# Routed experts in two parts: one batch's token lists and tiles apart from those of the other three

## What was changed

The experts' work is split in two. The first part is batch 0 alone: its lists have a buffer of their own, with room for 1024 tokens per expert, and its table has 24 tiles (16 full, and one more per expert). The second part is batches 1 to 3, with room for 3072 tokens per expert and 56 tiles, so there are 80 tiles in all where there were 72. The table is made twice, in two shorter pieces. SyncE loads the tiles of the first part once its table and the 16 scatters of batch 0 are done, and those of the second part once the other 48 are. All of VectorE's and TensorE's routing still stands ahead of the first tile in their programs, and all 64 scatters stand ahead of the first result store in GpSimd's. GpSimd computes all eight rstds of the first norm ahead of the scatters, where it had computed two of them between the scatters of batches 0 and 1. The two buffers are cleared with three DMAs of 1024 rows per group of heads instead of two of 1280. In SBUF the routing's scratch tiles no longer share memory with the tiles of the experts' loop.

```diff
--- before.py
+++ after.py
@@ -39,10 +39,13 @@
 
 NE, FE = 8, 512
 HE = FE // P
-TILES = 2 * NT + NE
+
+FIRST = 2 * TB + NE
+TILES = FIRST + 2 * (NT - TB) + NE
 AHEAD = 8
-ZERO_ROWS = 1280
-XROWS = NG * 2 * ZERO_ROWS
+ZERO_ROWS = 1024
+ROOM = (N, (B - 1) * N)
+XROWS = (NG * ZERO_ROWS, 2 * NG * ZERO_ROWS)
 W1, B1, W2, B2 = 0, FE, FE + HE, 2 * FE + HE
 PK = B2 + C
 
@@ -148,7 +151,7 @@
         parts_dram = nc.dram_tensor("parts_dram", [2, 3, B * P, N], BF16, kind="Internal").ap()
         max_dram = nc.dram_tensor("max_dram", [NBUF, 2, 3, 32 * P], BF16, kind="Internal").ap()
 
-        xbuf = nc.dram_tensor("xbuf", [XROWS, C + 1], F32, kind="Internal").ap()
+        xbuf = [nc.dram_tensor(f"xbuf{i}", [XROWS[i], C + 1], F32, kind="Internal").ap() for i in range(2)]
 
         ybuf = nc.dram_tensor("ybuf", [2 * T + TILES * P, C], F32, kind="Internal").ap()
 
@@ -169,7 +172,7 @@
         aside = sb("aside", [P, TILES], U32)
         tri = sb("tri", [P, P])
         ones = sb("ones", [P, P])
-        base = sb("base", [P, B + 1, NE])
+        base = sb("base", [P, B + 2, NE])
         v8 = sb("v8", [P, NT, 8])
         pos = sb("pos", [P, 2, NT], U32)
         wpair = sb("wpair", [P, 3, NT])
@@ -220,6 +223,16 @@
         wg = sb("wg", [P, HID1], at=rt)
         w3 = sb("w3", [P, H1, C], at=rt)
         gu_b = sb("gu_b", [P, 2, H1], at=rt)
+        tab = sb("tab", [1, 2, TILES], I32, at=rt)
+        ex = ExitStack()
+        wst = sb("wst", [P, 4, PK], at=ex)
+        xt = sb("xt", [P, AHEAD, C + 1], at=ex)
+        xT = sb("xT", [P, 2, P], at=ex)
+        hid = sb("hid", [P, 2, HE, P], at=ex)
+        yb = sb("yb", [P, TILES, C], at=ex)
+        goes = sb("goes", [P, TILES], U32, at=ex)
+        beyond = sb("beyond", [P, 2], at=ex)
+
         ro = ExitStack()
         ocm = sb("ocm", [P, 2, 512], at=ro)
         y1 = sb("y1", [P, 2, 4, C], at=ro)
@@ -245,15 +258,6 @@
         jump = sb("jump", [1, TILES, NE - 1], at=ro)
         tabf = sb("tabf", [1, 2, TILES], at=ro)
         ro.close()
-        tab = sb("tab", [1, 2, TILES], I32, at=rt)
-        ex = ExitStack()
-        wst = sb("wst", [P, 4, PK], at=ex)
-        xt = sb("xt", [P, AHEAD, C + 1], at=ex)
-        xT = sb("xT", [P, 2, P], at=ex)
-        hid = sb("hid", [P, 2, HE, P], at=ex)
-        yb = sb("yb", [P, TILES, C], at=ex)
-        goes = sb("goes", [P, TILES], U32, at=ex)
-        beyond = sb("beyond", [P, 2], at=ex)
         ex.close()
         yg = sb("yg", [P, 2, 2, 4, C], at=rt)
         yin = sb("yin", [P, 2, 4, C], at=rt)
@@ -330,8 +334,8 @@
         (zeros_ready, x_zeroed, moe_const, bias_added, xs_ready) = sems("zeros_ready x_zeroed moe_const bias_added xs_ready")
         (oT_done, ocm_ready, proj_done, var_ready, rstd_ready, x1_ready, x1T_done, xc_ready, route_done) = \
             sems("oT_done ocm_ready proj_done var_ready rstd_ready x1_ready x1T_done xc_ready route_done")
-        (hot_ready, rank_done, pos_ready, x_scattered, tab_ready, gap_ready, e2_ready, bn_ready) = \
-            sems("hot_ready rank_done pos_ready x_scattered tab_ready gap_ready e2_ready bn_ready")
+        (hot_ready, rank_done, pos_ready, first_scattered, rest_scattered, tab_ready, gap_ready, e2_ready, bn_ready) = \
+            sems("hot_ready rank_done pos_ready first_scattered rest_scattered tab_ready gap_ready e2_ready bn_ready")
         (wst_ready, x_turned, xT_ready, up_done, relu_done, down_done, y_ready, y_stored) = \
             sems("wst_ready x_turned xT_ready up_done relu_done down_done y_ready y_stored")
         xt_loaded = [sem(f"xt_loaded{i}") for i in range(AHEAD)]
@@ -560,8 +564,9 @@
 
             def clear(g):
 
-                for i in range(2):
-                    to = xbuf[bass.ds(g * (2 * ZERO_ROWS) + i * ZERO_ROWS, ZERO_ROWS), :]
+                for i in range(3):
+                    to = xbuf[1][bass.ds(g * (2 * ZERO_ROWS) + i * ZERO_ROWS, ZERO_ROWS), :] if i < 2 else \
+                        xbuf[0][bass.ds(g * ZERO_ROWS, ZERO_ROWS), :]
                     sp.dma_start(to.rearrange("(r p) c -> p r c", p=P),
                                  zeros[:].unsqueeze(1).broadcast_to([P, ZERO_ROWS // P, C + 1])).then_inc(x_zeroed, 16)
 
@@ -604,17 +609,23 @@
                              (w3[:], d["w3_w"]), (gu_b[:], d["gu_b"])):
                 sp.dma_start(dst, src).then_inc(mid_loaded, 16)
 
-            def load_tile(it, k):
-                row = sp.value_load(tab[0:1, 1, bass.ds(it * AHEAD + k, 1)], min_val=0, max_val=XROWS - P)
-                sp.dma_start(xt[:, k, :], xbuf[bass.ds(row, P), :]).then_inc(xt_loaded[k], 16)
+            def load_tile(it, k, part):
+                row = sp.value_load(tab[0:1, 1, bass.ds(it * AHEAD + k, 1)], min_val=0, max_val=XROWS[part] - P)
+                sp.dma_start(xt[:, k, :], xbuf[part][bass.ds(row, P), :]).then_inc(xt_loaded[k], 16)
             sp.wait_ge(tab_ready, 1)
-            sp.wait_ge(x_scattered, 16 * 2 * NT)
+            sp.wait_ge(first_scattered, 16 * 2 * TB)
             for k in range(AHEAD):
-                load_tile(0, k)
-            with sp.Fori(0, TILES // AHEAD - 1) as it:
+                load_tile(0, k, 0)
+            with sp.Fori(0, FIRST // AHEAD - 1) as it:
                 for k in range(AHEAD):
                     sp.wait_ge(y_ready, it * AHEAD + k + 1)
-                    load_tile(it + 1, k)
+                    load_tile(it + 1, k, 0)
+            sp.wait_ge(tab_ready, 2)
+            sp.wait_ge(rest_scattered, 16 * 2 * (NT - TB))
+            with sp.Fori(FIRST // AHEAD - 1, TILES // AHEAD - 1) as it:
+                for k in range(AHEAD):
+                    sp.wait_ge(y_ready, it * AHEAD + k + 1)
+                    load_tile(it + 1, k, 1)
 
             sp.wait_ge(y_stored, 16 * TILES)
             for n in range(NS):
@@ -784,17 +795,17 @@
                 for t in range(b * TB, (b + 1) * TB):
                     for j in range(2):
                         to = bass.IndirectOffsetOnAxis(ap=pos[:, j, t:t + 1], axis=0)
-                        pool.indirect_dma_start(xbuf, to, xs[:, j, t, :], None).then_inc(x_scattered, 16)
+                        if b == 0:
+                            pool.indirect_dma_start(xbuf[0], to, xs[:, j, t, :], None).then_inc(first_scattered, 16)
+                        else:
+                            pool.indirect_dma_start(xbuf[1], to, xs[:, j, t, :], None).then_inc(rest_scattered, 16)
             pool.wait_ge(ring_used, ALL_USES)
             pool.wait_ge(moe_const, 2)
             ch.link(pool.tensor_copy(xs[:, :, :, C].bitcast(U32), target[:]))
-            for b in range(3):
-                for h in range(2):
-                    first_rstd(2 * b + h)
-            pool.wait_ge(x_zeroed, 16 * 2 * NG)
+            for n in range(NS):
+                first_rstd(n)
+            pool.wait_ge(x_zeroed, 16 * 3 * NG)
             scatter(0)
-            for h in range(2):
-                first_rstd(6 + h)
             for b in range(1, B):
                 scatter(b)
 
@@ -1694,7 +1705,8 @@
             ch.link(dve.memset(up[:], 1.0))
             ch.link(dve.tensor_tensor_scan(up[:], up[:], up[:], 0.0, ALU.mult, ALU.add))
             ch.link(dve.tensor_scalar(up128[:], up[:, 0:32], float(P), float(-P), ALU.mult, ALU.add))
-            ch.link(dve.tensor_scalar(base[:, 0, :], iota8[:], float(T), None, ALU.mult))
+            for i in range(2):
+                ch.link(dve.tensor_scalar(base[:, 2 * i, :], iota8[:], float(ROOM[i]), None, ALU.mult))
 
             def first_stats(n):
                 h = n % 2
@@ -1725,8 +1737,9 @@
             def places(b):
                 dve.wait_ge(rank_done, b + 1)
                 got = PS[:, 6 + b % 2, TB * NE:(2 * TB + 1) * NE].rearrange("p (t e) -> p t e", e=NE)
-                dve.tensor_tensor(base[:, b + 1, :], got[:, TB, :], base[:, b, :], ALU.add)
-                ch.link(dve.tensor_tensor(rank[:], got[:, 0:TB, :], base[:, b:b + 1, :].broadcast_to([P, TB, NE]), ALU.add))
+                at = b + 1 if b else 0
+                dve.tensor_tensor(base[:, at + 1, :], got[:, TB, :], base[:, at, :], ALU.add)
+                ch.link(dve.tensor_tensor(rank[:], got[:, 0:TB, :], base[:, at:at + 1, :].broadcast_to([P, TB, NE]), ALU.add))
                 ch.link(dve.tensor_tensor(place[:], hot[:, b % 2, :, :, :],
                                           rank[:].unsqueeze(1).broadcast_to([P, 2, TB, NE]), ALU.mult))
                 ch.link(dve.tensor_reduce(posf[:], place[:], AX.X, ALU.add))
@@ -1736,6 +1749,28 @@
             def stats_of(b):
                 for h in range(2):
                     first_stats(2 * b + h)
+            def table(part):
+
+                i0, i1 = (FIRST, TILES) if part else (0, FIRST)
+                n, first, end = i1 - i0, 2 * part, B + 1 if part else 1
+                past_n, jump_n, tabf_n, up_n = past[:, 0:n, :], jump[:, 0:n, :], tabf[:, :, 0:n], up[:, 0:n]
```

(38 more changed lines are left out.)

## What the kernel has to compute

```python
# x: (4, 1024, 128); each block is x = _layernorm(x + block(x))
x = _layernorm(x + _L0_attn_ref(x, ...))     # attention, 16 heads of 8
x = _layernorm(x + _L0_ffn_ref(x, ...))      # experts, below
x = _layernorm(x + _L1_attn_ref(x, ...))     # diagonal state space + gated MLP
x = _layernorm(x + _L1_ffn_ref(x, ...))      # two layers of windowed attention + MLP

def _L0_ffn_ref(x, W_router, b_router, W1, b1, W2, b2):   # 8 experts, D_FF 512
    flat_x = x.reshape(-1, D)                             # 4096 tokens x 128
    logits = flat_x @ W_router + b_router
    top_vals, top_idx = jax.lax.top_k(logits, TOP_K)      # TOP_K = 2
    ...
    router_weights = jax.nn.softmax(sparse_logits, axis=-1)
    final_output = jnp.zeros_like(flat_x)
    for e in range(NUM_EXPERTS):
        expert_mask = jnp.any(top_idx == e, axis=-1)
        h = jax.nn.relu(flat_x @ W1[e] + b1[e])
        y = h @ W2[e] + b2[e]
        w = router_weights[:, e] * expert_mask.astype(x.dtype)
        final_output = final_output + y * w[:, None]
    return final_output.reshape(Bv, Sv, D)
```

## Baseline

| | |
|---|---|
| time, median of 3 runs | 2120.95 us (2120.24 to 2122.22) |
| profiled execution | 2118.02 us, its span 2116.2 us |
| PE busy | 1767.6 us (84%) |
| DVE busy | 1517.1 us (72%) |
| ACT busy | 1292.4 us (61%) |
| POOL busy | 908.3 us (43%) |
| share of the chain that ended last: POOL at L787, the scatters to `xbuf` | 3% |

### Its profile

One profiled execution on the slowest core, in us unless ns is written; L12 is line 12 of the kernel. 1 busy time (PEld: TensorE's weight loads), 2 busy tenths in 40 slices (PEclk: granted clock), 3 DMA queues, 4 the chain that ended last, 5 costly groups with the idle time before them and its releaser, 6 DMA issues.

```text
span 2116.2 us, 42924 instructions
## 1 busy us (share of the span) xinstructions
PE 1767.6 (84%) x13221; PEld 932.6 (44%) x13296; DVE 1517.1 (72%) x2850; ACT 1292.4 (61%) x3208; POOL 908.3 (43%) x895
## 2 busy tenths in 40 slices
PE   5899998999999996179948869989979598998793
PEld 2122222222222226168835536666656366666562
DVE  3888887888889945235558658888846488888466
ACT  2577776877878884045536647777733467777431
POOL 3422000000000005745566459888911389898312
PEclk8899999999999997589969989999989799999897
DMA  4343332322233114122220301111100011111000
GB/s 114 92 110 85 60 59 53 73 50 51 58 65 69 34 27 129 50 59 61 61 67 26 93 18 29 27 30 29 27 6 0 10 28 29 30 25 31 11 0 40
DMA packets 106424, 101.24 MB, mean 48 GB/s; under 512 B 19040, under 2 KB 79584, under 8 KB 105760
## 3 DMA queue, kind: packets, MB, share of 16 engines
q1 hardware_dynamic: 101920, 90.37, 19.0%
q0 software_dynamic: 4352, 8.95, 1.2%
HBM read 43.10 MB, written 39.26 MB: 39 GB/s over the span
## 4 chain that ended last, share of the span: by engine, by line
PE 50%; POOL 15%; DVE 12%; issue 11%; ACT 8%; DMA 1%; SPq 1%; DVEq 0%; POOLq 0%; ACTq 0%
PE PS L1289 10%; PE PS L1276 10%; PE PS L1250 6%; POOL rqk L874 4%; POOL qkr L880 4%; PE PS L1412 4%; DVE mx L1636 3%; PE PS L1598 3%; POOL xbuf L787 3%; PE PS L1420 3%; POOL qkr L886 2%; ACT pbuf L1140 2%; PE PS L1606 2%; PE PS L1533 2%; PE PS L1457 2%
## 5 line engine op out<-in xcount | busy, mean ns | idle before, releaser
L1636 DVE TENSOR_REDUCE mx<-PS 128x2 f32<-128x1024 f32 x512 | 603.2, 1221 | 112.7 <-PE PS L1250 110.7
L935 ACT ACTIVATE probs<-PS 128x512 f32<-128x512 f32 x1024 | 550.4, 597 | 168.4 <-PE PS L1276 163.4
L1276 PE MATMUL PS<-qst,kst 128*128 128x512 bf16 (+1 forms) x949 | 300.5, 390 | 16.8 <-issue 10.5
L718 POOL CAST mparts<-mneg 128x16 bf16<-128x16 f32 x32 | 6.3, 198 | 645.5 <-DVE mneg L1640 645.5
L1289 PE MATMUL PS<-probs,vaug 128*32 128x512 f32 x2048 | 275.8, 611 | 6.0 <-ACT probs L935 0.8
L1140 ACT ACTIVATE pbuf<-PS,nb 128x128 f32<-128x128 f32 x512 | 183.6, 389 | 66.1 <-DVE nb L1931 66.1
L874 POOL TENSOR_TENSOR rqk<-rin,neghalf 128x16 f32<-128x16 f32 x64 | 207.6, 3244 | 5.3
L1510 PE MATMUL PS<-wl,hs 128*128 128x512 f32 x384 | 187.8, 626 | 9.0 <-DVE prod L1919 5.0
L1250 PE MATMUL PS<-kst,qst 64*128 64x512 bf16 x1024 | 168.6, 396 | 31.6 <-DMA kst<-parts_dram 10.5
L1276 PEld LDWEIGHTS PS<-qst,kst 75*128 75x128 bf16 (+1 forms) x1024 | 67.0, 98 | 264.9 <-ACT probs L935 229.9
L886 POOL TENSOR_TENSOR qkr<-qkr,rqk 128x512 f32<-128x512 f32 x128 | 156.5, 1244 | 11.7 <-POOL qkr L880 11.7
(11 more groups left out here) (252 smaller groups left out, 3290.2 us busy)
## 6 DMA issues: line engine op xcount, KB each, us to landing
xbuf<-zeros SPq DMA_DIRECT2D x32, 645.0 KB, 7.7
veven<-vodd SPq DMA_DIRECT2D x129, 128.0 KB, 2.3
qst<-parts_dram SPq DMA_DIRECT2D x288, 32.0 KB
kst<-parts_dram SPq DMA_DIRECT2D x288, 32.0 KB
xt<-xbuf SPq DMA_DIRECT2D x72, 64.5 KB, 1.9
parts_dram<-parts SPq DMA_DIRECT2D x6, 768.0 KB, 4.6
wpk<-in_moe_w SPq DMA_DIRECT2D x16, 256.0 KB, 4.6
yg<-ybuf SPq DMA_DIRECT2D x16, 256.0 KB, 3.2
```

Source lines behind the costliest of these rows:

```text
L935: act.activation(probs[:, s % 2, h, :], PS[:, score_bank(u, s, h), :], ACT.Exp).then_inc(exp_done, 1)
L1276: pe.matmul(PS[:, score_bank(u, s, h), :], kst[rows, u, h, kt * P:(kt + 1) * P], qst[rows, u, h, 512 * half:512 * half + 512], start=True, ...
L1636: dve.tensor_reduce(mx[:, half, k % 2, h:h + 2, k % 8 // 2], PS[:, bank:bank + 2, :], AX.X, ALU.max, negate=True).then_inc(ring_used, 1)
```

## Expected

GpSimd's scatters were taken to hold up everything else, with later tiles bound by TensorE. Last result at 1049 to 1056 against 1073.6 us, and 0 to 2 us for zeroing, gave about 19.5 us less: 2101.5 us, range 2095 to 2110.

## On the chip

New time over old: 0.9911, so faster.

| | before | after |
|---|---|---|
| time, median of 4 runs each | 2120.59 us (2116.50 to 2122.22) | 2102.36 us (2097.52 to 2103.54) |
| ratio | | 0.9911, 95% interval 0.9897 to 0.9925 |
| profiled execution, its span | 2118.02, 2116.2 us | 2102.57, 2100.7 us |
| first and last result store begin | 920.3, 1073.6 us | 921.9, 1055.6 us |

The change makes the kernel 18 us, or 0.9%, faster. The profiled executions differ by 15.5 us.

A forecast was written before the change was run, and what follows sets the result against it.

The forecast's parts named there:

- the first part's tiles start at about 866: Experts' first part: the router's chain ends at about 864 us, and 24 tiles run from about 866 to 923 us.
- hidden in the first part: Experts' loop: the eight tiles more were to add no time, as they run in the first part beside the scatters.
- they land by 920 to 928: GpSimd's 64 scatters: started at about 835 us, they would end at 916 and have landed by 920 to 928 us.
- 9 us for issuing beside the tiles: GpSimd's scatters: indirect transfers beside expert tiles take 1.18 us instead of 0.96, adding up to 9 us over some 40.
- the landing of the last scatter + 10 + 55 x 2.16 us: Experts' second part: when the last of its 56 results comes, 1049 to 1056 us against 1073.6 before.
- the forecast's slow case: End of the experts: scatters landed at 927 us, last result at 927 + 10 + 55 x 2.16 = 1056 us.
- The 2.16: Experts' loop, bound by TensorE: us per tile, from 153.3 / 71 over the results of the kernel before.
- the 10 us: Start of the experts' second part: 10 us added after the scatters' landing in the sum for the last result.
- the start of the scatters: GpSimd: with the last two rstds computed first, scatters start at about 835 us, against 823.2 us before.
- an earlier table: Router: the last batch's normalised rows come about 10 us earlier; despite a second table its chain ends about 864, not 870 us.
- 0 to 2 us: Zeroing during attention: moving 20% more bytes, three transfers of 1024 rows per group for two of 1280, costs 0 to 2 us.
- its rival: Zeroing delays attention's loads: about 3 us more per group, 49 us over 16 groups, 2150 us in all; no chance given.

## Review

### Why the prediction was right

The forecast was 2101.5 us in a range of 2095 to 2110; 2102.36 was measured. The main cause is the one it named: tiles of the first batch run beside the scatters of the others. The routed experts' tiles used to wait until all 64 scatters of GpSimd had landed, and TensorE stood idle for it from 868 to 913 us. Now the 24 tiles of batch 0 run during the other 48 scatters. With the same lists, tables and 80 tiles, but every tile held until all scatters were done, the kernel took 2145.82 us; with the overlap it took 2102.36. The overlap is worth some 43 us. Without it the rest of the change is a loss of 27 us (2145.82 against 2118.93 us in the kernel before), which fits its two costs as they were seen singly: 9.8 us for the later scatters, in the kernel before with that order alone, and 17.8 us for eight tiles more.

The difference, term by term, by the time of the last result, which came at 1073.1 us before (VectorE's write; the store starts 0.5 us later) and at 1055.0 after:

- **The first result comes 47.6 us earlier**, at 872.1 instead of 919.7 us. The step "the first part's tiles start at about 866" held: the first expert matmul began at 866.4, and what it had waited for last was VectorE's first copy of weights, behind the routing and the tables.
- **Eight tiles more** are 8 x 2.23 = 17.8 us of work. 2.23 us is the pace of the loop (2.22 to 2.28 per tile in groups of eight in every kernel, but for the first group with 1.98 to 2.00 and the last with 2.15 to 2.16). The prediction called them hidden in the first part, and the trace bears that out: TensorE waited at the end of the first part all the same, and by an estimate from these rows a shorter first part would only have made that wait longer. They are not free in general. In the kernel without the hole (below) nothing is left to hide them in.
- **The hole between the parts** costs 10.8 us: results come at 917.2 and then at 930.2, 13.0 us apart where the pace is 2.2.
- **Slightly slower tiles** make up the remaining 1 us: -47.6 + 17.8 + 10.8 + 1 = -18.

**The end of the scatters.** The step "they land by 920 to 928" held: the last starts at 920.6 and, at 2.4 us from issue to landing, has landed at 923. One term in it was oversized. I charged 9 us for issuing beside the tiles, from the longer result stores of the kernel before; it was 3.7 us (47 steps in 63.7 us beside the tiles against 60.0 us alone). Beside the tiles, the scatters that take longer lie next to VectorE's copies of an expert's weights. GpSimd's and VectorE's timelines of the changed kernel:

```profile
884.43 0.96 POOL L801 DMA_INDIRECT xbuf<-xs,pos  x1 [0.30 <-issue]
...
886.96 1.38 POOL L801 DMA_INDIRECT xbuf<-xs,pos  x1 [0.30 <-issue]
888.64 1.02 POOL L801 DMA_INDIRECT xbuf<-xs,pos  x1 [0.30 <-issue]
889.97 0.96 POOL L801 DMA_INDIRECT xbuf<-xs,pos  x1 [0.30 <-issue]
891.24 1.40 POOL L801 DMA_INDIRECT xbuf<-xs,pos  x1 [0.30 <-issue]
```

```profile
884.43 0.80 DVE L1801 COPY wst<-wpk 128x1156 f32 x1 [0.39 <-DVE yb L1815]
...
886.74 0.76 DVE L1801 COPY wst<-wpk 128x1156 f32 x1 [0.65 <-DVE yb L1815]
...
888.78 0.77 DVE L1801 COPY wst<-wpk 128x1156 f32 x1 [0.58 <-DVE yb L1815]
...
891.04 0.76 DVE L1801 COPY wst<-wpk 128x1156 f32 x1 [0.57 <-DVE yb L1815]
```

A scatter that begins 0.2 us into a copy takes 1.38 or 1.40 us; the one at 889.97, which no copy meets, takes 0.96. Where the copy begins 0.14 us behind the scatter (888.64) it takes 1.02, and the one at 884.43, which begins together with a copy, takes 0.96. The Trainium skill, in "SBUF — State Buffer", section "SBUF: two separate sides", says that a DMA issued from GpSimd cannot have its descriptors written while VectorE copies fp32 from SBUF to SBUF in one of its two-port modes. The trace agrees in part: 0.4 us are lost where the scatter begins inside a copy, but nothing where both begin at once. No run here took the copy away, so it is a reading and not a test.

**From the last landing to the end.** The last of the second part's 56 results was put at the landing of the last scatter + 10 + 55 x 2.16 us. It came at the landing + 11.8 + 55 x 2.19, some 3 us later than that. The landing in turn was 4 us earlier than in the forecast's slow case (923 against 927), so the two errors nearly cancelled; that the last store came at 1055.6 us, where the slow case has 1056, is luck to that extent. The 2.16 was a mean over all tiles, with the quick first eight in it. What the 10 us left out is, as far as the rows show, TensorE's program, which transposes tile i + 2 before it multiplies the second matrix of tile i. When tile 25 isn't there yet, tiles 23 and 24, whose rows were loaded long ago, stand still as well: only 22 results are out at 917.2 us, and the other two come after the hole. No run changed that order, so its share is not measured. The restart is also at the low clock. The granted clock was 0.61 of full speed over the hole on average, so for most of it at the lower of its two levels, 1.2 and 2.4 GHz, and the first eight matmuls behind it took 1.92 us where the eight ahead of the hole took 1.13. The kernel before began its tiles from a clock of 0.50 as well, so this belongs to the 10 us and not to what was missing from them. The Trainium skill's page "TensorE: Matmul & The Clock Gate", section "HAM oscillation — how this bites in real kernels", describes just this, a wait for data that lets the clock fall so that the next work starts slow; the trace agrees.

**The order of the rstds.** In the change GpSimd computes all eight rstds of the norm ahead of its scatters. The prediction took that as given, put the start of the scatters rightly (835 forecast, 836.4 measured), and set against it an earlier table. The runs show that it is a plain loss. In the kernel before, this order alone made 2128.72 us of 2118.93. In the changed kernel, with the last two rstds put back behind the first batch's scatters, the time was 2093.33 us: the tiles started 4.0 us later, the scatters ended 10.9 us earlier, and the hole went. The first part is 24 tiles, some 53 us of TensorE's work from 866 us, and the other scatters need until 923 us; so the scatters, and not the tables, set the start of the second part.

**Zeroing.** The buffers are cleared with 20% more bytes, for which the forecast took 0 to 2 us, and its rival up to 49 us. With that zeroing alone the kernel before took 2120.52 against 2118.93 us, a ratio of 1.0012 with an interval from 0.9998 to 1.0027. The cost is small, and not told apart from nothing.

**What was not foreseen behind the experts.** Behind the last result store, the changed kernel takes 1045.1 us to the end, the kernel before 1042.6: 2.5 us of the gain were lost there. The next block's first gate matmuls show it, in the kernel before and then in the changed one:

```profile
1109.94 1.13 PE L1457 MATMUL PS<-o_all,wg 128*128 128x512 f32 x2 [0.78 <-ACT o_all L1064]
1110.91 1.02 PE L1457 MATMUL PS<-o_all,wu 128*128 128x512 f32 x2
...
1114.76 0.66 PE L430 MATMUL PS<-ident,xr 128*128 128x128 f32 x4 [1.11 <-ACT xr L1045]
...
1118.69 1.05 PE L1437 MATMUL PS<-ow,y_cm 128*128 128x128 f32 x8
```

```profile
1091.79 2.08 PE L1468 MATMUL PS<-o_all,wg 128*128 128x512 f32 x2 [0.78 <-ACT o_all L1075]
1093.66 1.92 PE L1468 MATMUL PS<-o_all,wu 128*128 128x512 f32 x2
...
1101.52 1.05 PE L1448 MATMUL PS<-ow,y_cm 128*128 128x128 f32 x8
```

The same matmuls take twice as long, behind a stretch in which the granted clock was at 0.50 in both kernels; in one the clock had risen by then and in the other not. The first eight of them end 6.0 us after the first one begins, instead of 3.7 us. Most of that is made up at once, as TensorE in the kernel before then waits 1.1 us for its next input: the next step, L1437 or L1448, begins 8.8 us after the first gate matmul before and 9.7 us after it in the changed kernel. So the late clock explains about 1.0 of the 2.5 us there, and the cause of the rest stays open. Neither is tied to the overlap. The kernel before with all rstds ahead of the scatters also began these matmuls slowly and took only 0.7 us longer behind its last store than the kernel before; the changed kernel without the overlap began them fast and took 0.3 us longer.

Attention ended 1.7 to 4.6 us earlier in the three kernels with the split (791.2 to 792.0 us) than in the three without it (793.7 to 795.8). The router then took it back, 44.3 us from attention's last output to the last rstd in the changed kernel against 40.5 in the kernel before with the same order of rstds. The zeroing isn't the reason, as its run shows. What is stays open; nothing of the verdict hangs on it.

### What to carry to other kernels

Where a serial issuer (here indirect DMAs at 1.27 us each) holds back a stage bound by another engine, cutting the data so that the first piece can start early is worth the idle time that it fills, less the padding that each more piece brings; count the padding by the full price of a tile, unless the engine would wait for the next piece anyway. Then ask what sets the start of the second piece: if it is the issuer, nothing may stand ahead of its first issue that the first piece doesn't need. And in a software-pipelined loop, in which the program takes up a later tile before it finishes an earlier one, a late input also holds the tiles already in the pipe.

### What the runs showed of the hardware that had not been expected

- The expert loop nearly kept its pace beside the scatters: 2.28 us per tile in tiles 9 to 16 with scatters and 2.24 to 2.26 without.
- How long a scatter takes beside a VectorE copy of 0.76 to 0.80 us depends on where it begins: 1.38 to 1.40 us when 0.2 us into the copy, 1.02 when 0.14 us ahead of it, 0.96 when together with it, as with no copy near.
- The granted clock can rise at different points of the same instructions. From the first transposes behind the experts to the first gate matmul it is 17.9 us in the changed kernel with and without the overlap (1073.89 to 1091.79 and 1118.44 to 1136.35), yet the first two gate matmuls took 2.08 us in the one and 1.12 in the other. In the six kernels compared, the clock had risen by then in three and not in the other three.
